# Softmax weights normalised with the queries on the partitions, the gate logit as a key column, and latent queries projected by block parity

### Which function is being tuned?

```python
Q, K, V = x @ wq, x @ wk, x @ wv              # 16 heads of 8 channels
local = window_attention(Q, K, V)             # blocks of 32 queries, each sees its last 32 keys
GQ = x @ wgq                                  # 8 latent heads of 8 channels
GK, GV = pool(x @ wgk), pool(x @ wgv)         # 64 latents, one for 16 tokens
lp = softmax(where(latent <= s // 16, GQ @ GK.T / sqrt(8), -inf))
rem = (lp @ GV) @ r_out_w
gl = sigmoid(einsum('bhsd,hd->bhs', Q, gate_local_w))
gr = sigmoid(einsum('bhsd,hd->bhs', Q, gate_remote_w))
x = layernorm(x + (gl * local + gr * rem) @ w_out)
h = silu(tlin(x, w1)) * tlin(x, w2)           # 128 -> 512
h = gelu(tlin(h, h1)); h = gelu(tlin(h, h2))  # 512 -> 512, twice
x = layernorm(x + tlin(h, w3))                # 512 -> 128
```

### What was edited?

The local and latent weights are divided by their denominators while queries are still on the partitions. VectorE sums the exponentials along the free dimension and inverts 16 (local) or 8 (latent) sums for each partition; GpSimd multiplies the weights by them ahead of the turn. The ones-products, the large reciprocals and the products behind them go. The latent maximum is subtracted on VectorE and no longer by a matmul.

The logit of the local gate comes out of the score matmul: each block of keys has one column more, which holds the gate weights, in the place of a key that no query sees. ScalarE takes its hyperbolic tangent from PSUM, and VectorE multiplies one plus that into the reciprocal. The projection of the local gate logit, its tangent and GpSimd's part in it go.

The latent queries of even blocks are projected into the upper half of each 16 + 16 rows and those of odd blocks into the other half, so that one latent score matmul serves two blocks. Two PSUM banks (`side`) go round between the small products; the adding of the branches goes from GpSimd to VectorE, and the copy of the latent values out of PSUM to ScalarE. The four lists of ORDER are new throughout. The weights loaded first hold seven matrices instead of six.

```diff
@@ ORDER, beginnings @@
     "PE": (
-        "proj.gq.0 proj.k.0 proj.q.0 proj.v.0 scores.0 proj.gkv.0 proj.zl.0 lscores.0 scores.1 lshift.0 proj.zr.0 "
+        "proj.q.0 proj.gq.0 proj.k.0 proj.v.0 scores.0 proj.gkv.0 lscores.0 proj.zr.0 scores.1 lscores.1 proj.gq.1 "
...
@@ GpSimd @@
-            def gated_local(t):
...
-                pool.tensor_tensor(glo[:, :], gate[g % 2][:, 0, i * P:(i + 1) * P], loc[:, :], ALU.mult).then_inc(
-                    sem("glo_ready"), 1)
-
-            def combine(t):
...
-                pool.tensor_tensor(comb[:, :], glo[:, :], rmt[:, :], ALU.add).then_inc(sem("comb_ready"), 1)
+            def normal(t):
+
+                pool.wait_ge(sem("fac_ready"), t + 1)
+                r = pr[t % 2][:, :, :, :].rearrange("p b c j -> p (b c) j")
+                pool.tensor_tensor(r, r, fac[:, :].unsqueeze(2).to_broadcast([P, BPT * NC, W]), ALU.mult).then_inc(sem("norm_ready"), 1)
+
+            def latent_normal(t):
+                n = latents(t)
+                pool.wait_ge(sem("rlden_ready"), t + 1)
+                r = lpr[t % 2][:, :, :, 0:n].rearrange("p b c n -> p (b c) n")
+                pool.tensor_tensor(r, r, rlden[:, :].unsqueeze(2).to_broadcast([P, BPT * LC, n]), ALU.mult).then_inc(sem("lnorm_ready"), 1)
@@ ScalarE @@
+            def gate_local(t):
+
+                act.wait_ge(sem("sub_ready"), t + 1)
+                if t >= 2:
+                    act.wait_ge(sem("fac_ready"), t - 1)
+                act.activation(th[t % 2][:, :], scores_ps[:, :, :].rearrange("p k (r x) -> p (k r) x", x=2 * W)[:, :, W - 1],
+                               ACT.Tanh, scale=0.5).then_inc(sem("th_ready"), 1)
...
+            def latent_out(t):
...
+                act.activation(remp[0:64, :], side_bank(("lpv", t))[0:64, 0:P], ACT.Copy).then_inc(sem("remp_ready"), 1)
@@ VectorE @@
+            def latent_subtract(t):
...
+                dve.tensor_tensor(lpr[t % 2][:, :, :, 0:n].rearrange("p b c n -> p (b c) n"),
+                                  lscores_ps[:, :, :, 0:n].rearrange("p b c n -> p (b c) n"),
+                                  lmx[:, :].unsqueeze(2).to_broadcast([P, BPT * LC, n]), ALU.subtract).then_inc(sem("lsub_ready"), 1)
+
+            def row_sum(t):
...
+                dve.tensor_reduce(den[:, :], pr[t % 2][:, :, :, :].rearrange("p b c j -> p (b c) j"), AX.X, ALU.add).then_inc(
+                    sem("den_ready"), 1)
+
+            def reciprocals(t):
...
+                dve.reciprocal(rden[:, :], den[:, :]).then_inc(sem("rden_ready"), 1)
+
+            def factor(t):
...
+                dve.scalar_tensor_tensor(out=fac[:, :], in0=th[t % 2][:, :], scalar=1.0, in1=rden[:, :],
+                                         op0=ALU.add, op1=ALU.mult).then_inc(sem("fac_ready"), 1)
+
+            def latent_sum(t):
...
+                dve.tensor_reduce(lden[:, :], lpr[t % 2][:, :, :, 0:n].rearrange("p b c n -> p (b c) n"), AX.X, ALU.add).then_inc(
+                    sem("lden_ready"), 1)
...
-            def latent_reciprocals(t):
...
-                dve.reciprocal(rlden[:, :], pv_ps[64:128, 2, :]).then_inc(sem("rlden_ready"), 1)
...
-            def reciprocals(t):
...
-                dve.reciprocal(rden[:, :], pv_ps[:, 1, :]).then_inc(sem("rden_ready"), 1)
-
-            def weigh(t):
...
-                dve.tensor_tensor(loc[:, :], pv_ps[:, 0, :], rden[:, :], ALU.mult).then_inc(sem("loc_ready"), 1)
...
+            def combine(t):
...
+                dve.tensor_tensor(comb[:, :], side_bank(("pv", t))[:, 0:P], rmt[:, :], ALU.add).then_inc(sem("comb_ready"), 1)
@@ TensorE @@
-                for b in range(BPT):
-                    w = (i * BPT + b) * W
-                    mm = pe.matmul(lscores_ps[:, b, :, 0:n], gqa[:, w // W, :, :].rearrange("p a q -> p (a q)"), gkc[(g // GPB) % 2][:, :, 0:n],
+                for k in range(BPT // 2):
+                    w = i * BPT // 2 + k
+                    mm = pe.matmul(lscores_ps[:, 2 * k:2 * k + 2, :, 0:n].rearrange("p b c n -> p (b c) n"),
+                                   gqa[:, w, :, :].rearrange("p a q -> p (a q)"),
+                                   gkc[(g // GPB) % 2][:, :, :, 0:n].rearrange("p h c n -> p (h c) n"),
                                    start=False, stop=True, skip_group_check=True)
...
-            def latent_shift(t):
...
-                pe.matmul(lscores_ps[:, :, :, 0:n], ident_r[:, :], m, start=False, stop=True,
-                          skip_group_check=True).then_inc(sem("lshift_done"), 1)
...
-                for c in range(NC):
-                    mm = pe.matmul(pv_ps[32 * c:32 * c + 32, 1, :], ones_a, pT[t % 2][:, c, :, :].rearrange("p b q -> p (b q)"),
-                                   start=False, stop=True, skip_group_check=True)
...
-                        mm = pe.matmul(pv_ps[64 + 32 * c:96 + 32 * c, 2, :], ones_a, r,
-                                       start=False, stop=True, skip_group_check=True)
```

More of the change, by code:

```diff
@@ L72 @@
 RING = 3
+SIDE = 2
 NEG = -1.0e30
@@ L85 @@
 C_CM = C_ONE + 32
-C_LM = C_CM + NC
-C_END = C_LM + LC
+C_GM = C_CM + NC
+C_END = C_GM + NC
 def latents(t):
@@ L130, in ring_plan, with side_plan @@
     return {use: n for n, use in enumerate(order)}
+def side_plan():
+    return {use: n for n, use in enumerate(use for use in work_of("PE") if use[0] in ("pv", "lpv", "rem", "y", "x1_turn"))}
 def wide(f):
@@ L280, in seq_block @@
     use_at = {n: use for use, n in plan.items()}
+    side_of = side_plan()
+    side_at = {n: use for use, n in side_of.items()}
     with ExitStack() as ctx:
@@ L297, in seq_block @@
         lscores_ps = ps("lscores_ps", [P, BPT, LC, NL])
-        pv_ps = ps("pv_ps", [P, 4, 128])
-        mix_ps = ps("mix_ps", [P, 512])
+        side = [ps(f"side{i}", [P, 512]) for i in range(SIDE)]
         ring = [ps(f"ring{i}", [P, 512]) for i in range(RING)]
@@ L323, in seq_block @@
         qa = sb("qa", [P, GN // W, NA, W])
-        gqa = sb("gqa", [P, GN // W, NA, W])
-        kc = sb("kc", [P, NC, W + GN])
+        gqa = sb("gqa", [P, GN // W // 2, NA, W])
+        kc = sb("kc", [P, NC, GN // W + 1, 1 + W])
         vx = [sb(f"vx{i}", [P, GN // W, NC, NA, HD]) for i in range(2)]
-        gate = [sb(f"gate{i}", [P, 2, GN]) for i in range(2)]
+        gate = [sb(f"gate{i}", [P, GN]) for i in range(2)]
         qt = sb("qt", [P, GN])
         xpool = sb("xpool", [P, GL])
-        gkc = [sb(f"gkc{i}", [P, LC, NL]) for i in range(2)]
+        gkc = [sb(f"gkc{i}", [P, 2, LC, NL]) for i in range(2)]
         gvx = [sb(f"gvx{i}", [P, NL // 32, LC, NA, HD]) for i in range(2)]
         mx = sb("mx", [P, BPT * NC])
-        lnmx = sb("lnmx", [P, BPT * LC], F32R)
-        ident_r = sb("ident_r", [P, 128], F32R)
+        lmx = sb("lmx", [P, BPT * LC])
+        den = sb("den", [P, BPT * NC])
+        lden = sb("lden", [P, BPT * LC])
+        rden = sb("rden", [P, BPT * NC])
+        rlden = sb("rlden", [P, BPT * LC])
+        th = [sb(f"th{i}", [P, BPT * NC]) for i in range(2)]
+        fac = sb("fac", [P, BPT * NC])
         pr = [sb(f"pr{i}", [P, BPT, NC, W]) for i in range(2)]
@@ L418, in wait_free, with side_bank, wait_side @@
                 pe.wait_ge(sem(name), value)
+        def side_bank(use):
+            return side[side_of[use] % SIDE]
+        def wait_side(pe, use):
+            n = side_of[use] - SIDE
+            if n < 0:
+                return
+            kind, t = side_at[n]
+            reader = {"pv": "comb_ready", "lpv": "remp_ready", "rem": "rmt_ready", "y": "res_ready", "x1_turn": "x1_lo_ready"}[kind]
+            pe.wait_ge(sem(reader), t + 1)
         block = ctx.enter_context(nc.Block())
@@ L517, in first_rstd @@
                 rstd(t, 1, "var_ready", ve[:, i:i + 1], rs[:, i:i + 1], "rstd_ready")
-            def gate_one(g):
-                pool.wait_ge(sem("gate_ready"), 2 * g + 1)
-                pool.tensor_scalar(gate[g % 2][:, 0, :], gate[g % 2][:, 0, :], 1.0, None, ALU.add).then_inc(sem("gate_one"), 1)
             def part(t, h):
@@ L564, in _ @@
             do = {"front": front, "split": split_w, "lo": split_h, "rstd": first_rstd, "rstd2": second_rstd,
-                  "gate": gate_one, "part": part, "gated": gated_local, "comb": combine, "x1_rows": x1_rows}
+                  "part": part, "norm": normal, "lnorm": latent_normal, "x1_rows": x1_rows}
             for kind, *at in work_of("Pool"):
@@ L599, in out_of @@
                         r = slice(32 * a, 32 * a + 32)
-                        act.activation(gqa[r, :, a, :], bank(("gq", g))[r, :].rearrange("p (b q) -> p b q", q=W), ACT.Copy,
-                                       scale=QK_SCALE).then_inc(sem("gqa_ready"), 1)
+                        act.activation(gqa[r, :, a, :], bank(("gq", g))[r, 0:GN // 2].rearrange("p (b q) -> p b q", q=W),
+                                       ACT.Copy).then_inc(sem("gqa_ready"), 1)
                 else:
                     if g >= 2:
-                        act.wait_ge(sem("comb_ready"), GT * (g - 1))
```

(148 more changed lines are left out.)

101 lines of the change are left out of this document (34 added, 67 removed), and 172 rows, old and new, of the table ORDER.

### What does the profiler show before the change?

One profiled execution on the slowest core, in us unless ns is written; L12 is line 12 of the kernel. 1 busy time (PEld: TensorE's weight loads), 2 busy tenths in 40 slices (PEclk: granted clock), 3 DMA queues, 4 the chain that ended last, 5 costly groups with the idle time before them and its releaser, 6 DMA issues.

```text
span 216.5 us, 5918 instructions
## 1 busy us (share of the span) xinstructions
PE 196.9 (91%) x2171; PEld 165.2 (76%) x2171; DVE 173.0 (80%) x418; ACT 167.1 (77%) x289; POOL 156.9 (72%) x166
## 2 busy tenths in 40 slices
PE   0879997997999999999999999999999999989960
PEld 0347784756788989878788979789899989979850
DVE  6489999999999888889978978989886669235663
ACT  2474688666799998777498889798898987999550
POOL 7035999867659868973879969679999879873221
PEclk9999999999999999999999999999999999999995
DMA  4880500100001000000000000200001000001001
GB/s 141 340 303 0 148 0 5 32 20 2 3 5 48 5 3 0 3 3 0 3 2 5 3 0 3 76 0 3 5 5 29 3 24 3 3 0 29 25 27 48
DMA packets 6481, 7.32 MB, mean 34 GB/s; under 512 B 688, under 2 KB 5168, under 8 KB 6192
## 3 DMA queue, kind: packets, MB, share of 16 engines
q1 hardware_dynamic: 6448, 6.86, 9.8%
HBM read 5.81 MB, written 1.05 MB: 32 GB/s over the span
## 4 chain that ended last, share of the span: by engine, by line
PE 67%; ACT 10%; DVE 8%; issue 7%; POOL 3%; DMA 2%; POOLq 0%; SPq 0%; DVEq 0%; ACTq 0%
PE ring L1103 16%; PE scores_ps L997 11%; PE ring L1107 10%; PE ring L1119 6%; PE ring L974 5%; PE lscores_ps L1017 5%; ACT gqa L600 3%; PE pv_ps L1052 2%; PE ring L968 2%; ACT qa L584 2%; DMA wp<-proj_w 2%; PE pv_ps L1068 2%; PE mix_ps L1082 2%; PE mix_ps L1089 2%; ACT h_hi L633 1%
## 5 line engine op out<-in xcount | busy, mean ns | idle before, releaser
L512 POOL TENSOR_TENSOR h_lo<-hf,h_hi 128x512 fp32r<-128x512 f32 x42 | 53.8, 1286 | 15.4 <-ACT h_hi L633 15.2
L1103 PE MATMUL ring<-h_hi,w_hi 128*128 128x256 f32 x288 | 49.1, 291 | 1.3 <-ACT h_hi L633 1.3
L532 POOL TENSOR_TENSOR prT<-pT,cst 128x512 f32<-128x512 f32 x32 | 40.7, 1282 | 2.7 <-DVE pT L796 2.6
L1103 PEld LDWEIGHTS ring<-h_hi,w_hi 128*128 128x128 f32 x288 | 39.6, 189 | 3.8 <-issue 1.8
L1107 PE MATMUL ring<-h_lo,w_hi 128*128 128x256 f32 x216 | 37.5, 281 | 0.0
L633 ACT ACTIVATE h_hi<-hf 128x512 fp32r<-128x512 f32 x48 | 30.1, 630 | 3.9 <-DVE hf L876 3.5
L655 ACT ACTIVATE hf<-ring,sc 128x256 f32<-128x256 f32 x64 | 27.5, 472 | 7.2 <-PE ring L1119 6.9
L1107 PEld LDWEIGHTS ring<-h_lo,w_hi 128*128 128x128 f32 x216 | 30.6, 188 | 0.4 <-DVE h_lo L884 0.4
L997 PE MATMUL scores_ps<-kc,qa 128*128 128x256 f32 x128 | 30.6, 382 | 0.0
L499 POOL TENSOR_TENSOR rs<-ve,negh 128x1 f32<-128x1 f32 (+1 forms) x24 | 14.7, 612 | 17.1 <-DVE ve L912 9.9
L997 PEld LDWEIGHTS scores_ps<-kc,qa 128*128 128x128 f32 x128 | 23.2, 191 | 3.3 <-issue 0.7
(11 more groups left out here) (100 smaller groups left out, 454.3 us busy)
## 6 DMA issues: line engine op xcount, KB each, us to landing
hf<-ffn_w SPq DMA_DIRECT2D x2, 1024.0 KB, 8.5
xT<-x_cols SPq DMA_DIRECT2D x4, 256.0 KB, 4.3
xr<-x_rows SPq DMA_DIRECT2D x4, 256.0 KB, 4.0
out<-fin SPq DMA_DIRECT2D x8, 128.0 KB, 1.8
hf<-ffn_w SPq DMA_DIRECT2D x1, 512.0 KB, 6.1
wp<-proj_w SPq DMA_DIRECT2D x1, 320.0 KB, 4.4
cst<-consts SPq DMA_DIRECT2D x1, 290.0 KB, 4.8
hf<-ffn_w SPq DMA_DIRECT2D x1, 256.0 KB, 2.7
```

Source lines behind the costliest of these rows:

```text
L512: pool.tensor_tensor(h_lo[stage][:, c, x], hf[stage][:, c, x], h_hi[stage][:, c, x].bitcast(F32), ALU.subtract).then_inc(sem(f"lo{stage}_r ...
L532: pool.tensor_tensor(prT[t % 2][:, :, :, h, :].rearrange("p c b q -> p (c b) q"), pT[t % 2][:, :, :, :].rearrange("p c b q -> p (c b) q"), ...
L1103: pe.matmul(o, w_hi[w][:, c], hi[k], start=(start and k == 0), stop=False, skip_group_check=True)
```

### How long did it take before?

| | busy us | share of the span |
|---|---|---|
| TensorE matmul (PE) | 196.9 | 91% |
| VectorE (DVE) | 173.0 | 80% |
| ScalarE (ACT) | 167.1 | 77% |
| GpSimd (POOL) | 156.9 | 72% |

### Faster or slower?

The kernel now needs 2.8% less time.

The changed kernel takes 213.59 us (median of four runs, 213.0 to 214.75) against 220.0 us before: a ratio of 0.9721, with an interval of 0.9666 to 0.9777. The profiled execution took 214.75 us, with a span of 213.0 us. That is the longest of the four, and the one profiled before (218.24 us) was shorter than its median, so the two profiles are only 3.5 us apart in span.

What follows compares the result with a forecast made beforehand. TensorE was taken to bound 20 to 170 us, then GpSimd and VectorE; from 220.3 us, that stage's 146 instead of 150 us, 1 to 2 us at the beginning and some slack leave 213.5 us, 8 in 10 between 207 and 220.

Steps and rivals of the forecast that it cites:

- TensorE bounds the kernel where the change acts: From 20 to 170 us TensorE, busy for 146.41 of 150 us, sets the time.
- some 31 us leave TensorE: Ones-products, latent shift, half the gate products and cheaper latent scores free some 31 us, nearly all between 20 and 170 us.
- GpSimd goes from 157 to about 172 us: GpSimd drops 20.6 us of gate work and gains two normalisations costing some 36 us.
- VectorE comes out level, ScalarE level or 2 us lower: Whole kernel: VectorE drops 39 us and gains about 40 us; ScalarE stays level or falls some 2 us.
- the limit passes to GpSimd and VectorE: From 20 to 170 us the limit passes from TensorE at 146 us to GpSimd at about 139 and VectorE about 134.
- the sum of 213.5 us: Whole kernel: from 220.3 us, savings in the middle stage and the beginning, plus some slack, leave 213.5 us.
- 139 us at 95 in 100: GpSimd's 139 us in the middle stage, packed at about 95 in 100, make that stage take 146 instead of 150 us.
- the beginning gives 1 to 2 us: At the kernel's start the query projection, whose weights land first, opens the order and may save 1 to 2 us.
- the middle stage: The stretch from 20 to 170 us, where the change acts; forecast to take 146 instead of 150 us.
- slack for which it had no row: An allowance, given no size of its own, for some slack that the new fixed orders fill better.
- The way to a slower kernel: Middle stage: GpSimd and VectorE hold each other up, 154 us at 90 in 100, kernel about 223.5 us; chance 0.12.

Runs made afterwards that it cites:

- the two lighter kernels: Changed kernel with 96 low-part matmuls of the first hidden layer left out, 218.43 us; the second also moves one final normalisation behind two short VectorE operations, 219.02 us.

### Why the prediction came out at the right time, and where its steps failed

**The main cause.** TensorE does less work in the attention tiles. With the ones-products, a matmul as wide as the old shift and the second gate product put back, without effect on the results, the changed kernel took 222.48 us instead of 213.59. TensorE's busy time rose by 9.8 us, and the time by 8.9 us, which is more than the whole gain of 6.4 us. The rest of the change (structure, other engines' work and orders) is thus worth nothing without the release: at TensorE's old load it stood 1.15% above the kernel before. The products put back also lengthen the path of each tile; how much of the 8.9 us that makes was not separated.

**Not all of the gain is accounted for.** With the ones-products and the shift gone from the kernel before, the local gate product cut to 8 columns and its orders kept, it took 217.43 us against 219.8: 2.4 us, where the change brought 6.4. Shorter reciprocals alone brought 0.3 us, which is within the noise, and both edits together 3.3 us. What brought the other 3.1 us is open. One candidate are the fixed lists, made for the old lengths; old functions under other lists were not run. The profiles point at another. With both edits TensorE was busy for 191.1 us, and in the changed kernel, which also halves the number of latent score matmuls and has no local gate product at all, for 188.3 us. The rest of the span was 24.1 us and 24.7 us, so that the new lists keep TensorE no busier than the old ones did at nearly the same load. This is argued from two profiles and not shown by a run.

**Step "TensorE bounds the kernel where the change acts": right only in part.** It was read from 146.41 busy us in 150. That number is too high a measure: the records of matmuls overlap (the groups sum to 275 us in 196.9 us of busy time), so a short gap between two need not show in it. When 5.0 us of TensorE's busy time left that kernel and the order stayed, 2.4 us came of it. Weight loads were busy for 122.72 us of the same 150. The Trainium skill (Perfetto Trace Analysis, section Identifying the Most-Contended Engine) says that the busy share of matmuls is no good measure of how near TensorE is to its roofline, and names the busy share of weight loads as one of two to use instead. In this stretch the two shares are 98% and 82%. That the first says too much fits the 2.4 us; whether the second is the right size no run here shows.

**Step "some 31 us leave TensorE": mis-sized.** By group the rows did lose about 28 us (8.3, 6.5, 7.0, 4.0 and, for the latent scores, 2.4), but TensorE's busy time fell by 8.6 us. The sum added the busy times of groups, and groups overlap. The clearest case are the latent ones-products, priced at 8.3 us. Timeline of TensorE, kernel before:

```profile
127.49 0.30 PE L1068 MATMUL pv_ps<-lprT,gvx 128*32 128x128 f32 x1
127.50 0.30 PE L1070 MATMUL pv_ps<-lprT,cst 128*32 128x128 f32 x1
127.50 0.30 PE L1068 MATMUL pv_ps<-lprT,gvx 128*32 128x128 f32 x1
127.51 0.30 PE L1070 MATMUL pv_ps<-lprT,cst 128*32 128x128 f32 x1
127.62 0.27 PE L1068 MATMUL pv_ps<-lprT,gvx 128*32 128x128 f32 x1
127.63 0.27 PE L1070 MATMUL pv_ps<-lprT,cst 128*32 128x128 f32 x1
127.64 0.27 PE L1068 MATMUL pv_ps<-lprT,gvx 128*32 128x128 f32 x1
127.64 0.27 PE L1070 MATMUL pv_ps<-lprT,cst 128*32 128x128 f32 x1
```

Each starts within 10 ns of the product of values (L1068) beside it, in other columns of the array, and ends with it: by these records they cost next to nothing. The latent scores, forecast at 12 us from 17.5, took 15.1.

**Step "GpSimd goes from 157 to about 172 us": mis-sized.** It went to 165.6. Normalising 512 elements took 1050 ns, not the 1282 ns of the masking, and 256 took 618 ns: 30.1 us instead of 36.

**Step "VectorE comes out level, ScalarE level or 2 us lower": nearly right for VectorE,** which went from 173.0 to 169.7 us. ScalarE lost more than said, from 167.1 to 161.1 us.

**Step "the limit passes to GpSimd and VectorE": wrong for GpSimd, and not tried for VectorE.** With both normalisations on GpSimd cut to one element of each row, 22.7 us of its work left and the kernel took 212.87 us instead of 213.59. GpSimd, the term from which the sum of 213.5 us was made (139 us at 95 in 100), did not set the time. More work on TensorE still cost nearly its full length, 8.9 us for 9.8. Less work brought only part of it: with a further 96 matmuls left out, and a stall kept out by a wait on GpSimd, TensorE was busy for 10.6 us less and the kernel took 210.01 us, 3.6 us less. Up to some 2 us of these may be the kernel's own smaller stall, which the same wait takes away. So TensorE is near the point where it stops setting the pace; what takes over there is open, as no run of the changed kernel took work from VectorE.

**Step "the beginning gives 1 to 2 us": wrong.** The first matmul with w_out started at 33.7 us instead of 31.7, and the granted clock fell to 0.57 from 34 to 42 us, after TensorE had been busy for only 2.24 of the 4 us ahead. The gain lies all between the first and the last of these matmuls, 144.8 us instead of 153.3, and the part behind the last took 34.5 us instead of 31.5.

**That the time was met is luck.** The sum took 4 us from the middle stage, 1 to 2 us from the beginning, and the last 0.8 to 1.8 us from slack for which it had no row. Measured on the two profiles, the stretch between the first and the last matmul with w_out gave 8.5 us, the beginning cost 2.0 us and the end 3.0 us. A release read too large met a limit that was not there, and the misses at both ends covered the miss in the middle.

**The way to a slower kernel,** GpSimd and VectorE holding each other up in every tile, did not come: GpSimd waited 6.8 us in all for the factor, and VectorE 3.0 us for the normalised weights. They met in another place, the final normalisation, which is not part of the change: where two operations took 2.69 us instead of 0.7 in the changed kernel.

### What carries over to other kernels?

Price what leaves TensorE by the distance from one start to the next and not by the sums of groups: products in other columns of the array can start within 10 ns of each other and end together, and short gaps hide where records overlap. Judge a cut by the busy time that it really took away, read from its own profile, before reading anything from its time: one of the cuts here took nothing (197.7 us instead of 196.9), and another 5.0 us where 9.8 us were to be imitated. Adding work and taking work away are two tests: here 9.8 us more on TensorE cost 8.9 us, and 10.6 us less brought 3.6 us. When a lighter kernel comes out slower, look in the timeline for an operation at many times its usual length before judging the cut.

### What did the runs show of the hardware that was not expected?

VectorE's tensor_scalar from SBUF to SBUF (128 x 128, float32) has a median of 344 ns. In the changed kernel two of them took 2.69 us while GpSimd went from one operation to the next. In the two lighter kernels, with the 96 matmuls left out, two took 6.57 us (one alone 6.32 us) and 5.55 us, and ended 0.3 to 0.4 us behind GpSimd's run. A wait that makes GpSimd pause brought them to 1.70 us and the kernel from 217.82 to 210.01 us. The Trainium skill (SBUF — State Buffer, section Who interferes with whom) says that VectorE in a 2-port mode, which tensor_scalar can enter, and GpSimd contend for a shared pair of ports, and that the later one fully blocks until the first is done. The traces agree with the blocking. In the changed kernel each of the two waited about one GpSimd operation (1454 ns at most), as the page has it. In the two lighter kernels VectorE didn't get its turn between GpSimd operations either, over five of them in a row in the first (167.21 to 173.37 us). Nor do the recorded starts show VectorE as the later one: in the changed kernel, the first lighter one and the one with the wait its operation began at 170.55, 167.13 and 167.00 us, GpSimd's at 170.62, 167.21 and 167.08 us, and it was VectorE that waited. What decides was not tried.

GpSimd's product of 512 float32 weights with the factor, one value for each row of 32, took 1050 ns, where the masking of as many took 1283 ns. The mask is a broadcast too, over the rows and not along them, and the masking writes to another tile with gaps; which of these makes the difference was not tried.

Thirty-two bf16 products of constants took the place of 112 float32 ones in strips of 32 columns, the shift was cut to two columns and the gate product to 8. The rows of these groups fell from 30.1 to 17.5 us, and TensorE's busy time not at all (197.7 us against 196.9 us).
